# Expert stage: the steps of one tile spread over three tiles

### What does this kernel compute?

```python
x = x + _L0_attn_ref(_layernorm(x), ...)
h = _layernorm(x)
...
# combine[t, e]: weight of expert e for token t, zero but for 4 experts of 32
up = jnp.einsum('th,ehi->tei', h, Wu)
act = relu(up) ** 2
routed = jnp.einsum('tei,te,eih->th', act, combine, Wd)
shared = relu(h @ Wsu) ** 2 @ Wsd
out = x + routed + shared
```

### What was edited?

TensorE's step becomes `up(g)`, `tin(g+2)`, `turn(g-1)`, `down(g-2)`. ScalarE's becomes `relu(g)`, `x_in(g+2)`, `a_hi(g-1)`, `take_y(g-2)`, `w_hi(g)`; VectorE's `square4(g)`, `a_lo(g-1)`, `w_lo(g)`. The number of buffers stays. Since ScalarE now needs the owners of tiles g and g-2 from one word, it loads a word every four tiles (`PACK - 2`) instead of every five. Prologues and epilogues are changed to match.

```diff
--- before.py
+++ after.py
@@ -1469,14 +1469,14 @@
                                              max_val=(1 << OWNER_BITS * PACK) - 1)
                 yield k, (word >> OWNER_BITS * (k % PACK)) & E - 1
 
-        def owners_before(engine, g, n):
+        def owners_apart(engine, g, n):
 
             for k in range(n):
-                j = k % (PACK - 1)
+                j = k % (PACK - 2)
                 if j == 0:
-                    word = engine.value_load(owner_i[0:1, bass.ds(g + k - 1, 1)], min_val=0,
+                    word = engine.value_load(owner_i[0:1, bass.ds(g + k - 2, 1)], min_val=0,
                                              max_val=(1 << OWNER_BITS * PACK) - 1)
-                yield k, (word >> OWNER_BITS * j) & E - 1, (word >> OWNER_BITS * (j + 1)) & E - 1
+                yield k, (word >> OWNER_BITS * j) & E - 1, (word >> OWNER_BITS * (j + 2)) & E - 1
 
         def x_count(i, t):
 
@@ -1520,32 +1520,35 @@
                 split_product(bank[6 + u][:], lambda s, c: aT4[:, u, s, c * P:(c + 1) * P],
                               lambda s, c: wds[:, u, s, c * H:(c + 1) * H], EI // P).then_inc(sem("d4"), 1)
 
-            def step(i, t, u, e):
-                g = GROUP * i + t
+            def step(i, t, e, more=True):
+                g, u = GROUP * i + t, t % 2
                 up(g, u, e)
-                tin(i, t + 1, 1 - u)
-                down(g - 1, 1 - u)
-                turn(g, u)
+                if more:
+                    tin(i, t + 2, u)
+                turn(g - 1, 1 - u)
+                down(g - 2, u)
 
             pe.wait_ge(sem("sh_in"), NB * BT)
             pe.wait_ge(sem("owner_in"), 1)
             passes = passes_of(pe)
+            early = first_owners(pe, 2)
             tin(0, 0, 0)
-            up(0, 0, first_owners(pe, 1)[0])
             tin(0, 1, 1)
+            up(0, 0, early[0])
+            tin(0, 2, 0)
+            up(1, 1, early[1])
+            tin(0, 3, 1)
             turn(0, 0)
             with pe.Fori(0, PASSES - 1) as i, pe.If(i < passes):
-                for k, e in owners(pe, GROUP * i + 1):
-                    step(i, 1 + k, (1 + k) % 2, e)
-            rest = GROUP * passes
-            last = rest + GROUP - 1
-            for k, e in owners(pe, rest + 1, GROUP - 1):
-                if k < GROUP - 2:
-                    step(passes, 1 + k, (1 + k) % 2, e)
-            up(last, 1, e)
-            down(last - 1, 0)
-            turn(last, 1)
-            down(last, 1)
+                for k, e in owners(pe, GROUP * i + 2):
+                    step(i, 2 + k, e)
+            n = GROUP - 2
+            for k, e in owners(pe, GROUP * passes + 2, n):
+                step(passes, 2 + k, e, more=k < n - 2)
+            final = GROUP * passes + GROUP - 1
+            turn(final, 1)
+            down(final - 1, 0)
+            down(final, 1)
 
         def stage4_scalar(act):
             def x_in(g, u):
@@ -1579,31 +1582,40 @@
 
             def step(i, t, before, e, more=True, first=False):
                 g, u = GROUP * i + t, t % 2
-                a_hi(g - 1, 1 - u)
-                w_hi(g, u, e)
                 relu(g, u)
                 if more:
-                    x_in(g + 1, 1 - u)
-                take_y(i, t - 1, 1 - u, before, first)
+                    x_in(g + 2, u)
+                a_hi(g - 1, 1 - u)
+                take_y(i, t - 2, u, before, first)
+                w_hi(g, u, e)
 
             act.wait_ge(sem("vc_done"), 2 + N4)
             act.wait_ge(sem("owner_in"), 1)
             passes = passes_of(act)
-            early = first_owners(act, YRING + 1)
+            early = first_owners(act, YRING + 2)
             w_hi(0, 0, early[0])
             x_in(0, 0)
+            x_in(1, 1)
+            w_hi(1, 1, early[1])
             relu(0, 0)
-            x_in(1, 1)
-            for t in range(1, YRING + 1):
-                step(0, t, early[t - 1], early[t], first=True)
+            x_in(2, 0)
+            relu(1, 1)
+            x_in(3, 1)
+            a_hi(0, 0)
+            for t in range(2, YRING + 2):
+                step(0, t, early[t - 2], early[t], first=True)
             with act.Fori(0, PASSES - 1) as i, act.If(i < passes):
-                for k, before, e in owners_before(act, GROUP * i + YRING + 1, GROUP):
-                    step(i, YRING + 1 + k, before, e)
-            n = GROUP - YRING - 1
-            for k, before, e in owners_before(act, GROUP * passes + YRING + 1, n):
-                step(passes, YRING + 1 + k, before, e, more=k < n - 1)
-            a_hi(GROUP * passes + GROUP - 1, 1)
-            take_y(passes, GROUP - 1, 1, e)
+                for k, before, e in owners_apart(act, GROUP * i + YRING + 2, GROUP):
+                    step(i, YRING + 2 + k, before, e)
+            n = GROUP - YRING - 2
+            for k, before, e in owners_apart(act, GROUP * passes + YRING + 2, n + 2):
+                t = YRING + 2 + k
+                if k < n:
+                    step(passes, t, before, e, more=k < n - 2)
+                else:
+                    if k == n:
+                        a_hi(GROUP * passes + GROUP - 1, 1)
+                    take_y(passes, t - 2, t % 2, before)
 
         def stage4_vector(dve):
             def square4(g, u):
@@ -1620,22 +1632,25 @@
                 nc.vector.tensor_tensor(wds[:, u, 1], slot_of(wd8, e), wds[:, u, 0], ALU.subtract).then_inc(sem("wl4"), 1)
 
             def step(g, u, e):
+                square4(g, u)
                 a_lo(g - 1, 1 - u)
-                square4(g, u)
                 w_lo(g, u, e)
 
             dve.wait_ge(sem("owner_in"), 1)
             passes = passes_of(dve)
-            w_lo(0, 0, first_owners(dve, 1)[0])
+            early = first_owners(dve, 2)
+            w_lo(0, 0, early[0])
+            w_lo(1, 1, early[1])
             square4(0, 0)
+            square4(1, 1)
+            a_lo(0, 0)
             with dve.Fori(0, PASSES - 1) as i, dve.If(i < passes):
-                for k, e in owners(dve, GROUP * i + 1):
-                    step(GROUP * i + 1 + k, (1 + k) % 2, e)
+                for k, e in owners(dve, GROUP * i + 2):
+                    step(GROUP * i + 2 + k, k % 2, e)
             rest = GROUP * passes
-            last = rest + GROUP - 1
-            for k, e in owners(dve, rest + 1, GROUP - 1):
-                step(rest + 1 + k, (1 + k) % 2, e)
-            a_lo(last, 1)
+            for k, e in owners(dve, rest + 2, GROUP - 2):
+                step(rest + 2 + k, k % 2, e)
+            a_lo(rest + GROUP - 1, 1)
 
         HALF_PASS = GROUP // 2
 
```

### Where does the old version spend its time?

How to read it: one execution, slowest core, us unless ns; L and a number is a source line. 1 busy time by engine, 2 the same in 40 slices (tenths; PEclk the granted TensorE clock), 3 DMA queues, 4 the chain that set the end, 5 groups by cost and what they waited for, 6 DMA issues and landing times.

```text
span 1174.8 us, 17154 instructions
## 1 busy us (share of the span) xinstructions
PE 1071.5 (91%) x4892; PEld 848.9 (72%) x4893; DVE 583.8 (50%) x1126; ACT 546.0 (46%) x896; POOL 432.1 (37%) x327
## 2 busy tenths in 40 slices
PE   1999989999999999999979999979999999999950
PEld 0546768888788788878868888868777788877740
DVE  6976755914753292400165857204554445444433
ACT  3643526333333433333343342436676766766630
POOL 1012303221221132022252333256777676787330
PEclk9899999999999999999989999989999999999985
DMA  8605185516433523342572082246989989986459
GB/s 286 217 1 179 61 313 183 178 54 233 144 106 136 206 89 101 132 143 90 206 257 94 37 277 91 72 132 135 219 191 242 234 188 303 252 142 101 60 112 372
DMA packets 96914, 192.91 MB, mean 164 GB/s; under 512 B 12888, under 2 KB 32344, under 8 KB 96352
## 3 DMA queue, kind: packets, MB, share of 16 engines
q1 hardware_dynamic: 76464, 147.43, 36.0%
q0 software_dynamic: 18816, 39.87, 18.3%
q10 hardware_dynamic: 1584, 4.98, 1.2%
HBM read 137.78 MB, written 60.03 MB: 168 GB/s over the span
## 4 chain that ended last, share of the span: by engine, by line
PE 85%; DVE 6%; DMA 4%; issue 2%; ACT 1%; SPq 1%; ACTq 1%; POOL 0%; POOLq 0%; DVEq 0%
PE bank L600 37%; PE bank L916 22%; PE bank L1505 13%; PE bank L517 4%; PE bank L1497 3%; DMA last<-shx_d 2%; PE bank L1513 1%; PE bank L924 1%; PE bank L934 1%; SPq L1736 1%; DMA z_d<-zo 1%; DMA f<-in_L_attn_x 1%; PE bank L978 1%; DVE bns L307 1%; DVE mx L350 1%
## 5 line engine op out<-in xcount | busy, mean ns | idle before, releaser
L897 POOL TENSOR_TENSOR ksp_lo<-ra,ksp_hi 128x512 fp32r<-128x512 f32 x96 | 145.2, 1513 | 472.5 <-ACT ksp_hi L846 472.5
L1505 PE MATMUL bank<-w,xT 128*128 x672 | 166.4, 391 | 14.0 <-issue 12.7
L916 PE MATMUL bank<-vring,ksp_hi 128*128 128x512 f32 x512 | 159.4, 393 | 0.0
L1505 PEld LDWEIGHTS bank<-w,xT 128*128 128x128 f32 x672 | 123.2, 193 | 35.6 <-issue 21.3
L600 PE MATMUL bank<-wds,aT 128*128 128x512 f32 x504 | 138.0, 409 | 2.4 <-DVE aT L1615 2.2
L839 ACT ACTIVATE ra<-bank 128x512 f32<-128x512 f32 x96 | 57.4, 598 | 173.9 <-PE bank L600 170.4
L846 ACT ACTIVATE ksp_hi<-ra 128x512 fp32r<-128x512 f32 x96 | 60.7, 632 | 124.8 <-PE bank L916 124.2
L1620 DVE TENSOR_TENSOR wds<-w,wds 128x1024 fp32r<-128x1024 f32 x84 | 103.0, 1227 | 28.3 <-ACT wds L1570 27.9
L916 PEld LDWEIGHTS bank<-vring,ksp_hi 128*128 128x128 f32 x512 | 95.5, 188 | 20.1
L600 PEld LDWEIGHTS bank<-wds,aT 128*128 128x128 f32 x504 | 89.0, 190 | 19.7 <-DVE aT L1615 4.5
L600 PE MATMUL bank<-xcT_hi,wck_lo 128*128 128x512 f32 x256 | 101.7, 397 | 0.0
(11 more groups left out here) (260 smaller groups left out, 1936.0 us busy)
## 6 DMA issues: line engine op xcount, KB each, us to landing
vring<-wcv_d SPq DMA_DIRECT2D x64, 512.0 KB, 3.3
w<-in_L_ffn_Wu SPq DMA_DIRECT2D x32, 512.0 KB, 7.0
w<-in_L_ffn_Wd SPq DMA_DIRECT2D x32, 512.0 KB, 9.4
hT_d<-hT SPq DMA_DIRECT2D x16, 512.0 KB, 3.5
hTb<-hT_d SPq DMA_DIRECT2D x4, 2048.0 KB, 9.7
raw_wcv<-in_L_attn_Wcv SPq DMA_DIRECT2D x4, 1024.0 KB, 6.8
raw_wck<-in_L_attn_Wck SPq DMA_DIRECT2D x4, 1024.0 KB, 9.8
f<-in_L_attn_x SPq DMA_DIRECT2D x4, 1024.0 KB, 6.9
```

Of the source, the lines that this page charges most:

```text
L897: nc.gpsimd.tensor_tensor(ksp[1][:, i % 2], ra[:, i % 2], ksp[0][:, i % 2], ALU.subtract).then_inc(sem("klo_in"), 1)
L916: m = nc.tensor.matmul(bank[j][:], ksp[l][:, i % 2, j * P:(j + 1) * P], rhs(r), start=i == 0 and k == 0, stop=i == last and k == 2)
L1505: m = nc.tensor.matmul(bank[2 + u][:, 0:EI], xT4[:, u, c * P:(c + 1) * P], slot_of(wu8[:, :, c * EI:(c + 1) * EI], e), start=c == 0, stop= ...
```

### How fast was the old version?

| What | Value |
|---|---|
| time, median of 3 runs (lowest, highest) | 1173.25 us (1172.71, 1173.97) |
| profiled execution: its time, its span | 1176.57 us, 1174.8 us |
| TensorE busy, whole span | 1071.5 us (91%) |
| VectorE, ScalarE, GpSimd busy | 583.8, 546.0, 432.1 us |
| first product L1505, 8 a tile | 672 of 391 ns |
| second product L600 with `wds`, 6 a tile | 504 of 409 ns |
| ScalarE `wds` L1570, `yo` L1577 | 1057 ns, 687 ns each |
| GpSimd gather L1644, scatter-add L1666 | 1298 ns, 1593 to 1631 ns each |
| expert stage on TensorE | about 784 to 1133 us |

### What was expected?

TensorE bounds the expert stage, 30 us over its floor: 15 us of own loads and 3 us of ramp and clock stay, 12 us are gained, with the stage's end 1.5 us, 13 us in all: 1160 us, range 1151 to 1171 us.

### What happened to the run time?

The kernel now needs 1.8% less time.

The changed kernel takes 1153.96 us (median, 1152.85 to 1155.86) against 1173.61 us measured beside it: a ratio of 0.9822 (95% interval 0.9803 to 0.9841), 19.7 us less. The forecast was 1160 us.

A forecast was written before the change was run, and what follows sets the result against it.

The forecast's parts named there:

- The floor: TensorE's own work in the expert stage: 3.77 us a tile, not lowered by the diff; distance 0.36 us a tile, 30 us.
- ScalarE's reads of owners: Expert stage: some 17 TensorE stops while ScalarE loads owners, and the slow restarts behind them, should vanish; 12 us gained.
- TensorE's own reads of owners: Expert stage: TensorE's loads of owners, one in six tiles, stay; about 14 with 1.1 us each for stop and restart, 15 us.
- The ramp and the clock dip: TensorE in the expert stage: time over the floor that stays after the change, 3 us.
- The end of the stage: End of the expert stage: another product between the last transposes and the last product gives back 1.5 us.
- GpSimd: Next limit in the expert stage: some 3.8 us a tile against 3.9 to 3.95 expected; just keeps up, nothing taken off.
- The way to a slower kernel: Expert stage: full DMA queues, late scatters, four output buffers hold ScalarE; 4.2 us a tile, 1180 us; slower 0.07.

### Why the direction was right and the gain was larger than forecast

The main cause of the 19.7 us: the squared activations and the operands of the second product are now ready 1.8 and 1.7 us before TensorE loads them (medians), where it was 0.5 us, so neither they nor TensorE's own reads and loop turns stop it, and it works through the expert stage almost without stops, at 3.79 us a tile instead of 4.13 us, with a floor of 3.77 us. Moving the activation transposes and the second product back by one tile each, with the rows still transposed one tile ahead, gave the same 1.8 and 1.7 us and took 12.5 us off by itself (ratio 0.9894); transposing the rows two tiles ahead in the old order left the 0.5 us and gave nothing (1.0012); together they gave 19.7 us. Which of the two moved operands matters more, and what ScalarE's and VectorE's new order does alone, was not separated.

Where TensorE's time over the floor stood is read from the starts of the weight loads of the first products, step by step (one profile each; owners are the words that name the expert of each tile, and a pass is 12 tiles):

| Steps of TensorE, us over 3.77 us a step | before | before, 13 of ScalarE's reads moved |
|---|---|---|
| the first two | 4.3 | 2.7 |
| 7 held by ScalarE's first read of a pass | 5.9 | 5.7 |
| 6 held by another read of ScalarE | 4.4 | 0.0 |
| 7 with a read of TensorE inside a pass | 3.5 | 4.2 |
| 5 where TensorE's loop turns, with a read | 6.1 | 6.3 |
| 2 where TensorE leaves the loop, with a read | 3.9 | 2.2 |
| all others | 1.5 | 0.1 |
| sum (of the unrounded) | 29.6 | 21.1 |

In the old kernel's profile the granted clock fell to its lower level in the second step (791.5 to 794.9 us) and behind the loop's end (1085.1 to 1088.5 us), in the other one at neither place; that makes the 3.3 us between the two columns in those rows, and is part of why the profiled pair is further apart than the medians.

In the changed kernel the sum is 1.3 us: five steps between tiles 38 and 57, while landings are late, are 3.3 us too long together, the first three and the last are shorter than the floor, and nearly all others take 3.77 us.

Point by point:

- The floor. The prediction took 3.77 us a tile as TensorE's own work and 30 us as the most that could be won. That held: 27.9 us of it were won inside TensorE's steps (28.3 us by the starts of the weight loads).
- ScalarE's reads of owners. The prediction said that some 17 stops which start when ScalarE loads a word of owners would vanish, and gained 12 us for them. In the profile of the old kernel there are 13 such steps with 10.3 us, and all are gone: the size was right. When 13 of the 20 reads were moved in the old kernel to a place where ScalarE waits anyway, six of these steps fell to 3.77 us and 4.8 us went (ratio 0.9959).
- TensorE's own reads of owners. Here is the step that failed. The prediction left 15 us standing, 14 reads of 1.1 us, because a gap of 0.89 us of "issue" stood in front of a first product. Their sum was right for the old kernel (13.5 us in the table), but nothing of it stayed: in the changed kernel TensorE's idle time before its first products fell from 14.0 us to 0.4 us with the same 15 reads, and with 27 reads more the time stayed (1154.41 us against 1153.96 us). In the old kernel 28 reads more cost 8.5 us, 0.3 us each. So the cost belongs not to the read but to a TensorE whose sequencer has no lead. The gap that the prediction read is not an ordinary one either: it stands where TensorE's loop turns (branch instructions from 936.6 to 937.0 us, the read from 937.2 to 937.5 us). A read inside a pass shows as 0.24 us, and the one behind the loop's end as 1.94 us with a fall of the clock behind it:

```profile
913.57 0.24 issue
913.82 1.99 PE bank L1505 x8
...
1082.52 1.94 issue
1084.46 3.22 PE bank L1505 x8
1087.69 0.85 PE bank L1497 x4
```

- The sequencer's queue. The section "Sequencer Loop" of the Trainium skill's page "Advanced Engine Details and Errata" says that the sequencer pushes engine instructions into the engine's queue and executes control instructions itself. The two kernels with more frequent reads agree with that: 0 us where nothing makes TensorE stop, 0.3 us a read where something does.
- The ramp and the clock dip. The prediction left 3 us for them. They went too: the first two steps were 4.3 us over the floor and are now below it, though the stage's first product starts 1.9 us later, and the granted clock is 1.00 in every window from 800 to 1100 us where it was 0.93 from 1075 to 1100 us. Part of this is the luck of the profile: with the rows two tiles ahead in the old order, a stop of up to 1.9 us had no such fall behind it.
- The end of the stage. The prediction gained 1.5 us there. The idle time before the last second product went only from 1.48 to 1.34 us, and from the last first product to the last second product it is 2.2 us longer. One more second product lies between them, and ScalarE is held by output buffers.
- GpSimd. The prediction gave it some 3.8 us a tile, of which its row shows 2.9 us busy and the rest was put down to gaps, and took nothing off for it, expecting it just to keep up. While weights are loaded it took 3.93 us a tile, more than TensorE's 3.79, and fell behind; the last tiles let it catch up. Successive scatter-adds to one target, those of every other tile, are ordered by their landing, and landings took 4.5 to 9.6 us (median 5.2). ScalarE's waits for a free output buffer grew from 7.0 to 31.6 us. With scatter-adds of half the rows, the other half of the output left out, the changed kernel takes 1147.84 us, 6.1 us less, TensorE is at the floor in every window from 800 to 1100 us, and these waits are 5.8 us; but the old kernel also takes 3.7 us less with half the rows, and the difference of the two is within the intervals.

The total was near since misses partly cancelled. In the profiled pair TensorE's steps gave 27.9 us and not 12, and the start and the end took 4.1 us where the prediction added 1.5 us. The way to a slower kernel that was named, late landings that hold ScalarE through the four output buffers, is real, but halving the rows of the scatter-adds gave back only some 6 us; the kernel at 1180 us that it would have made needs over 20 us.

What the second row buffer's lead does is shown in part. In the kernel without it a late landing held ScalarE for 3.67 us and TensorE then waited 1.92 us for its rows; in the window 950 to 1000 us it ran 241 instructions against 259. Six output buffers instead of four halved ScalarE's waits there (17.6 against 35.3 us) and left the time where it was (1162.97 us), as GpSimd still waited for landings. With scatter-adds of half the rows it comes to 1152.91 us against 1147.84 us, those two intervals overlap, and TensorE is at the floor from 800 to 1100 us in both profiles. So late landings are what the lead guards against in the middle of the stage. How the 8 us between this half and the whole divide between the start of the stage (its first scatter-add comes 3.1 us later in the profiles) and the order in which landings, gathers and weight loads meet is open; no run separated them.

### What carries over to other kernels?

Measure the distance from the mean step to the best undisturbed step on the engine that sets the end: that is the prize, and giving each operand a full step of slack won nearly all of it here without more buffers. A gap called "issue" behind a register read is not a fixed price of the read; look how long before its use the operand ahead of it was ready, and whether a loop turns there. Then ask what the next engine in the chain needs per step, since here most of the gain of the middle of the stage reached the end only because the last tiles let GpSimd catch up.

### What did the runs show of the hardware?

- A read of a word into a register on TensorE's sequencer took 0.30 to 0.31 us (medians in four kernels, 15 to 43 reads each). It cost nothing where the operands were ready 1.7 us ahead (1154.41 us against 1153.96 us with 27 reads more), and about 0.3 us where they were ready 0.5 us ahead (8.5 us for 28 more).
- The same holds for a loop on TensorE: in the old kernel the steps in which it turns, read included, were 1.2 us longer (4.91 to 5.14 us against 3.77 us); in the changed kernel four of these five steps took 3.77 us, and so did the one behind the loop's end. The fifth took 5.02 us, behind squares that came just in time after a late landing (TensorE's weight load had waited 0.38 us for them).
- The first product after such a gap shows 1.99 us in the chain instead of 1.73 us, so a short stop costs about 0.26 us more than its own length.
- Behind the stop of 1.94 us at the loop's end the clock fell to its lower level, 1.2 GHz, in the old kernel's profile (0.83 granted on average from 1080 to 1090 us), and eight products took 3.22 us instead of 1.73 us.
- With the same number of bytes moved, a scatter-add of 128 rows of 2 KB landed in 4.5 to 9.6 us in the changed kernel. All that took over 6 us started before 1000 us, where weights are loaded and the windows' DMA share is 0.87 to 1.04. The landing, not GpSimd's 1.6 us of issue, sets how fast two scatter-adds to one target can follow.
